# An edge loop in steps of twelve chunks instead of eight, worked in triples, with the product kept in PSUM

**Profiler page.** How to read it: one execution, slowest core, us unless ns; L and a number is a source line. 1 busy time by engine, 2 the same in 40 slices (tenths; PEclk the granted TensorE clock), 3 DMA queues, 4 the chain that set the end, 5 groups by cost and what they waited for, 6 DMA issues and landing times. The chain is left out here.

```text
span 2640.2 us, 66043 instructions
## 1 busy us (share of the span) xinstructions
PE 2359.2 (89%) x18581; PEld 2213.0 (84%) x18581; DVE 2125.5 (81%) x4032; ACT 2023.7 (77%) x5015; POOL 1841.9 (70%) x1726
## 2 busy tenths in 40 slices
PE   5799679999999999999999989899999989999999
PEld 4687478888888888888888888888888888888877
DVE  8987668888888888888888888888888788788877
ACT  5845668888888888888888878788888878788855
POOL 6422577777777777777777777777777777777712
PEclk8699889999999999999999999999999999999999
DMA  9012644444444444444444444444444444444466
GB/s 280 21 56 92 218 115 119 118 120 119 118 119 118 119 119 119 120 118 122 120 120 118 118 115 120 119 119 119 119 121 117 118 115 120 118 118 119 116 192 212
DMA packets 196298, 328.70 MB, mean 125 GB/s; under 512 B 35689, under 2 KB 142581, under 8 KB 196273
## 3 DMA queue, kind: packets, MB, share of 16 engines
q0 software_dynamic: 78864, 219.23, 31.3%
q1 hardware_dynamic: 108813, 101.65, 13.9%
q10 hardware_dynamic: 8596, 7.52, 0.9%
HBM read 287.72 MB, written 40.55 MB: 124 GB/s over the span
## 5 line engine op out<-in xcount | busy, mean ns | idle before, releaser
L813 POOL DMA_INDIRECT hrow<-h_tab,idx x1568 | 1665.7, 1062 | 508.3 <-issue 449.1
L918 PE MATMUL ps_rel<-table,one 128*128 128x258 f32 x12544 | 1646.8, 284 | 34.5 <-ACT one L870 34.4
L918 PEld LDWEIGHTS ps_rel<-table,one 128*128 128x128 f32 x12544 | 1564.1, 190 | 50.5 <-issue 50.5
L991 DVE TENSOR_TENSOR hrow<-ps_rel,hrow 128x514 f32<-128x514 f32 x784 | 539.2, 688 | 409.5 <-DMA hrow<-h_tab,idx 394.5
L859 ACT CAST high<-hrow 128x514 fp32r<-128x514 f32 x784 | 488.4, 623 | 393.3 <-DVE hrow L991 392.6
L933 PE MATMUL ps_sum<-high,member 128*128 128x258 f32 x1568 | 436.5, 299 | 189.8 <-DVE low L995 188.8
L982 DVE TENSOR_SCALAR one<-typ_b,rel_id 128x512 fp32r<-128x512 f16 x1176 | 538.9, 485 | 3.5 <-DMA typ_b<-typ_row 3.5
L849 ACT ACTIVATE member<-iota,place 128x128 fp32r<-128x128 f32 x1568 | 537.7, 390 | 0.0
L995 DVE TENSOR_TENSOR low<-hrow,high 128x514 fp32r<-128x514 f32 x784 | 536.7, 685 | 0.1
L933 PEld LDWEIGHTS ps_sum<-high,member 128*128 128x128 f32 x1568 | 297.2, 190 | 246.7 <-issue 246.0
L933 PE MATMUL ps_sum<-low,member 128*128 128x258 f32 x1568 | 410.0, 282 | 0.0
(11 more groups left out here) (126 smaller groups left out, 1146.1 us busy)
## 6 DMA issues: line engine op xcount, KB each, us to landing
typ_b<-typ_row SPq DMA_DIRECT2D x392, 128.0 KB, 3.1
hrow<-h_tab,idx POOLq DMA_INDIRECT x1568
base_out<-work SPq DMA_DIRECT2D x49, 256.0 KB, 2.2
acc<-in_x SPq DMA_DIRECT2D x6, 1792.0 KB, 14.9
h_tab<-acc SPq DMA_DIRECT2D x9, 899.5 KB, 5.4
row<-base_out SPq DMA_DIRECT2D x14, 512.0 KB, 4.1
out<-done_row POOLq DMA_DIRECT2D x14, 512.0 KB, 4.7
row<-base_out SPq DMA_DIRECT2D x14, 384.0 KB, 3.6
```

The costliest lines, as they stand in the source:

```text
L813: nc.gpsimd.indirect_dma_start(rows, None, dram[table], bass.IndirectOffsetOnAxis(ap=index, axis=0)).then_inc(landed, 16)
L918: mm = nc.tensor.matmul(ps_rel[q % 2][:, c, 0:z.DM], one[:, g, k, ((q % 2) * 2 + c) * P:((q % 2) * 2 + c + 1) * P], t["table"][:, k, a, :] ...
L991: nc.vector.tensor_tensor(rows, ps_rel[q % 2][:, :, 0:z.DX], rows, ALU.mult).then_inc(msg_ready[q], 1)
```

**Starting point.**

- median of 3 runs: 2644.46 us
- the profiled execution: 2641.88 us, its span 2640.2 us
- busy, whole span: PE 89%, weight loads 84%, DVE 81%, ACT 77%, POOL 70%
- busy from 1000 to 2000 us: PE 915.0, DVE 816.7, ACT 810.8, POOL 765.4 us
- granted clock, 1000 to 2000 us: 1.00
- L995 DVE low, x784: 685 ns each
- L982 DVE one, x1176: 485 ns each
- L859 ACT high, x784: 623 ns each
- longest waits from 500 to 2500 us: DVE multiply for the gather 363.1 us, ACT copy for the multiply 358.4 us, PE add for the difference 172.4 us

**Reference program.**

```python
m = clifford_linear(h_src * r_uv, msg_w, msg_b)          # h_src = h[src], r_uv = relation[type]
gate = sigmoid(r_uv @ gate_w.T + gate_b)
m = m * gate[:, :, None]
norm = maximum(deg_src[src] * deg_dst[dst], 1.0) ** (-0.5)
m = m * norm[:, None, None]
h_agg = segment_sum(m, dst, num_segments=num_nodes)
h_out = clifford_linear(h_hc + h_agg, upd_w, upd_b)
# before it: h = maximum(layernorm(x), 0); after it: x + h_out
```

**Change tried.** The loop takes steps of twelve chunks: four triples, two groups of six. hrow, member and the landing semaphores get a second buffer for odd steps; a gather waits for the multiply two steps back. ps_rel has three banks in each of its two buffers; the product is written there instead of into hrow, and relate(q) waits for the difference of triple q - 2. The place one-hots of a group move from ScalarE (two Abs and one Relu per pair) to one VectorE tensor_tensor per group. Of the type one-hots, VectorE makes tile 0 with a tensor_tensor and ScalarE tiles 1 to 3 with three Abs and one Relu over all three; before, VectorE made tiles 0 to 2 with tensor_scalar and ScalarE tile 3. iota becomes fp16. The last step has only the one triple that holds edges, so 1,563 chunks are worked instead of 1,568. The counting of source degrees keeps its padded list of NT * COUNT columns under the name FLAT. The path for inputs whose groups span more than 128 nodes changes in its buffer indices only.

```diff
-BODY = 8
+GRP = 6
+BODY = 12
 COUNT = 16
...
-        assert self.PER * self.NT == self.CH and self.PER == COUNT and 0 < self.FULL < P and self.KT > 1
+        assert self.FLAT * P >= e and self.STEPS > 4 and 0 < self.FULL < P and self.KT > 1
 def prepare(nc, z, io, dram, t):
...
-        PAIRS = BODY // 2
+        TRI = 3
+        QS = BODY // TRI
         L = z.STEPS - 1
-        hrow = sb("hrow", [P, BODY, z.DX], F32)
+        TAIL = -(-(-(-z.E // P) - L * BODY) // TRI)
+        hrow = sb("hrow", [P, 2, BODY, z.DX], F32)
         high = sb("high", [P, BODY, z.DM], F32R)
         low = sb("low", [P, BODY, z.DM], F32R)
-        member = sb("member", [P, BODY, WIN], F32R)
+        member = sb("member", [P, 2, BODY, WIN], F32R)
         typ_b = sb("typ_b", [P, 2, GRP * P], F16)
...
-        ps_rel = [ctx.enter_context(nc.psum_tensor(f"ps_rel{n}", [P, 2, 512], F32)) for n in range(2)]
+        ps_rel = [ctx.enter_context(nc.psum_tensor(f"ps_rel{n}", [P, TRI, 512], F32)) for n in range(2)]
...
+        HALF = (z.STEPS - 2) // 2
         def over_steps(eng, step):
-            step(0, 0, True, False)
-            with eng.Fori(0, (L - 1) // 2) as j:
-                step(2 * j + 1, 1, False, False)
-                step(2 * j + 2, 0, False, False)
-            step(L, L % 2, False, True)
+            for n in range(2):
+                step(n, n, n // 2)
+            with eng.Fori(1, HALF) as j:
+                for n in range(2):
+                    step(2 * j + n, n, j)
+            for n in range(2 * HALF, z.STEPS):
+                step(n, n % 2, n // 2)
+        def live(i):
+            return TAIL if isinstance(i, int) and i == L else QS
+        def exists(i, q=0):
+            return not isinstance(i, int) or (i <= L and q < live(i))
         def places(q):
-            return slice(2 * q, 2 * q + 2)
+            return slice(TRI * q, TRI * q + TRI)
         def with_step(q, i):
-            return q % PAIRS, i + 1 + q // PAIRS
+            return q % QS, i + 1 + q // QS
...
-                    def step(i, odd, first, last):
...
+                    def step(i, odd, before):
+                        for q in range(live(i)):
+                            if q % 2 == 0:
+                                pool.wait_ge(idx_ready[q // 2], i + 1)
+                            at_least(pool, msg_ready[q], i - 1)
+                            hold(pool, passed[0])
+                            for k in range(TRI * q, TRI * q + TRI):
+                                gather(hrow[:, odd, k, :], "h_tab", idx[:, odd, k // GRP, k % GRP:k % GRP + 1], h_in[odd][q])
...
-                    def indices(i, odd, g):
-                        for q in range(2 * g, 2 * g + 2):
-                            at_least(act, h_in[q], 32 * (i - 1))
+                    def indices(i, g):
+                        odd = i % 2 if isinstance(i, int) else g_odd[0]
                         nc.scalar.copy(idx[:, odd, g, :], t["src16"][:, ds(i * BODY + g * GRP, GRP)]).then_inc(idx_ready[g], 1)
-                    def members(i, q):
...
+                    g_odd = [0]
                     def split(i, q):
                         at_least(act, summed[q], i)
                         act.wait_ge(msg_ready[q], i + 1)
-                        nc.scalar.copy(high[:, places(q), 0:z.DX], hrow[:, 2 * q:2 * q + 2, :]).then_inc(high_ready[q], 1)
-                    def last_distances(i, g):
+                        nc.scalar.copy(high[:, places(q), 0:z.DX], ps_rel[q % 2][:, :, 0:z.DX]).then_inc(high_ready[q], 1)
+                    def distances(i, g):
                         act.wait_ge(typ_in[g], 16 * i + 16)
                         at_least(act, rel_ready[2 * g + 1], i)
-                        nc.scalar.activation(one[:, g, z.KT - 1, :], typ_b[:, g, :], ACT.Abs,
...
+                        for k in range(1, z.KT):
+                            last = nc.scalar.activation(one[:, g, k, :], typ_b[:, g, :], ACT.Abs,
+                                                        bias=t["rel_id"][:, k:k + 1], scale=-1.0)
+                        last.then_inc(type_off[g], 1)
+                    def onehots(i, g):
+                        act.wait_ge(type_off[g], i + 1)
+                        part = one[:, g, 1:z.KT, :]
+                        nc.scalar.activation(part, part.bitcast(F32), ACT.Relu, bias=1.0, scale=-1.0).then_inc(one_ready[g], 1)
+                    def step(i, odd, before):
+                        g_odd[0] = odd
                         split(i, 0)
-                        last_onehots(i, 1)
...
+                        if exists(i, 2):
+                            onehots(i, 1)
+                        if exists(i, 1):
+                            split(i, 1)
+                        if exists(i + 2):
+                            indices(i + 2, 0)
+                        if exists(i + 1):
+                            distances(i + 1, 0)
+                        if exists(i, 2):
+                            split(i, 2)
+                        if exists(i + 1):
+                            onehots(i + 1, 0)
+                        if exists(i, 3):
+                            split(i, 3)
+                        if exists(i + 2, 2):
+                            indices(i + 2, 1)
+                        if exists(i + 1, 2):
+                            distances(i + 1, 1)
+                    for n in range(2):
+                        for g in range(2):
+                            indices(n, g)
+                    distances(0, 0)
+                    onehots(0, 0)
+                    distances(0, 1)
                     over_steps(act, step)
...
+                            pe.wait_ge(one_first[g], i + 1)
                             pe.wait_ge(one_ready[g], i + 1)
-                            pe.wait_ge(one_last[g], i + 1)
                         r, n = with_step(q - 2, i)
-                        at_least(pe, msg_ready[r], n)
-                        for c in range(2):
+                        at_least(pe, low_ready[r], n)
+                        for c in range(TRI):
                             for k in range(z.KT):
                                 for a in range(2):
-                                    mm = nc.tensor.matmul(
-                                        ps_rel[q % 2][:, c, 0:z.DM],
-                                        one[:, g, k, ((q % 2) * 2 + c) * P:((q % 2) * 2 + c + 1) * P],
-                                        t["table"][:, k, a, :], start=(k == 0 and a == 0), stop=(k == z.KT - 1 and a == 1))
+                                    col = ((q % 2) * TRI + c) * P
+                                    mm = nc.tensor.matmul(ps_rel[q % 2][:, c, 0:z.DM], one[:, g, k, col:col + P],
+                                                          t["table"][:, k, a, :], start=(k == 0 and a == 0),
+                                                          stop=(k == z.KT - 1 and a == 1))
                         mm.then_inc(rel_ready[q], 1)
-                    def add(i, q):
+                    def add(i, q, odd):
                         g = q // 2
+                        if q % 2 == 0:
+                            pe.wait_ge(member_ready[g], i + 1)
+                            at_least(pe, added[g], 2 * i)
                         pe.wait_ge(high_ready[q], i + 1)
                         pe.wait_ge(low_ready[q], i + 1)
-                        if q % 2 == 0:
-                            at_least(pe, added[g], 2 * i)
-                        for c in range(2):
+                        final = q % 2 == 1 or not exists(i, q + 1)
+                        for c in range(TRI):
                             for a, half in enumerate((high, low)):
-                                mm = nc.tensor.matmul(ps_sum[g][:, 0:z.DM], member[:, 2 * q + c, :], half[:, 2 * q + c, :],
+                                mm = nc.tensor.matmul(ps_sum[g][:, 0:z.DM], member[:, odd, TRI * q + c, :],
+                                                      half[:, TRI * q + c, :],
                                                       start=(q % 2 == 0 and c == 0 and a == 0),
-                                                      stop=(q % 2 == 1 and c == 1 and a == 1))
+                                                      stop=(final and c == TRI - 1 and a == 1))
                         mm.then_inc(summed[q], 1)
-                    def step(i, odd, first, last):
...
+                    def step(i, odd, before):
+                        first = isinstance(i, int) and i == 0
+                        for q in range(QS):
+                            if exists(i, q):
+                                relate(i, q)
+                            if q < 2:
+                                if not first:
+                                    add(i - 1, q + 2, 1 - odd)
+                            elif exists(i, q - 2):
+                                add(i, q - 2, odd)
...
-                    def onehots(i, g, tiles):
...
+                    def first_types(i, g):
```

(137 more changed lines are left out.)

54 lines of the change are left out of this document (9 added, 45 removed).

**Outcome.** The kernel now needs 2.6% less time.

The changed kernel takes 2573.9 us (median of 4 runs, 2572.8 to 2574.7) against 2644.4 us before: a ratio of 0.9735, with a 95% interval of 0.9718 to 0.9752. It is faster, by 70.5 us.

What follows compares the result with a forecast made beforehand. The prediction took the edge loop to be bound by Pool's gathers: 1.28 us for 1,563 chunks is 2,001 us, 170 less than 2,171, so 2644 - 170 = 2474, rounded up to 2480 us, between 2410 and 2595.

Steps and rivals of the forecast that it cites:

- Pool sets the pace at 1.25 us per chunk: Edge loop: a median gather of 947 ns, with neighbours 0.30 us apart, makes Pool the slowest engine at 1.25 us per chunk.
- The long gathers go with the tensor_scalar comparisons: Edge loop: removing the tensor_scalar comparisons also removes the long gathers beside them, so gathers take 947 ns, not 1,062.
- The second row buffer lets Pool run ahead: Edge loop: two row buffers and the product in PSUM let Pool run a step ahead; no separate size given.
- 1.28 instead of 1.25 us, because everything else is busy: Edge loop: jitter, with all other engines over 80% busy, raises Pool's 1.25 to 1.28 us per chunk, 2,001 us for 1,563.
- The other engines' terms: Edge loop, work per chunk: TensorE 1.20 us, VectorE 1.18 us (7.05 us per group of six), ScalarE 1.04 us.
- The way to the other side, a longer ring through two PSUM buffers: Edge loop: multiply, copy, difference before TensorE's refill keep VectorE 18% idle; 1.44 us per chunk, 2724 us; chance of slower 0.10.
- Nothing moves outside the loop: Before and after the edge loop: no change in time, so only the loop's 170 us come off 2644 us.
- the case that gathers keep their mean: Edge loop: gathers stay at 1.06 us on average, the loop takes 2,107 us and the kernel 2580 us; no separate chance.

**Why the forecast of 2480 us was too low.**

The kernel became faster, 2573.9 us instead of 2644.4, because Pool's row gathers pace the edge loop and the change shortened Pool's time there by 66 us: 31.2 us because fewer gathers are lengthened, 30.1 us of gaps between gathers, 4.7 us for five gathers less. It did not become 170 us faster because two new VectorE instructions with both operands in SBUF (the comparisons that make the type and the place one-hots) still lengthen the gathers that start during them, by 151 us in all. With one operand of each read from PSUM, and the same instructions on VectorE otherwise, the kernel took 2424.65 us. "Excess" is what gathers take above 947 ns, the median gather of the kernel before; the "difference" is VectorE's subtraction that makes the low part.

- **Pool sets the pace at 1.25 us per chunk.** The first half held: 1,562 of 1,563 gathers of the changed kernel start 0.305 us after the one before, with no wait for anybody. 0.946 + 0.305 us is 1.25 us, but the measured pace is 1.347 us, because the mean gather takes 1,043 ns.
- **The long gathers go with the tensor_scalar comparisons.** This is the step that failed: the prediction let the long gathers go with the tensor_scalar comparisons and put what the new instructions do to a gather at nothing. It had seen long gathers beside such comparisons in the timeline and took that neighbour for the whole cause. In the kernel before, the excess of 182.6 us was made up of 102.5 us at gathers that started during the difference (both operands in SBUF) and 78.5 us at the tensor_scalar. The change cured the first, by leaving the product in PSUM, and replaced the second by two tensor_tensor that do nearly twice its harm: 101 us at the type comparison, 50 us at the places. With the product back in SBUF alone the time was 2639.6 us, all the gain lost, with 63.6 us more excess and a loop 63.6 us longer. With the type comparison alone back as tensor_scalar the time was 2529.1 us, faster than the change, with an excess of 107.2 us. The loop took 2104.8 us and not 2,001: the 151 us, less the 47 us that the prediction had allowed for jitter (0.03 us for each of 1,563 chunks).
- **The second row buffer lets Pool run ahead.** It does, but it isn't needed in the changed kernel: with the old wait put back (a gather waits for the difference one step back) the time was 2568.1 us and Pool's idle time the same 478 us. In the kernel before, a second buffer alone gave 2594.0 us: 28 us of idle time and 23 us of excess less. So these 28 us of waits went with the second buffer in steps of eight, and in steps of twelve they stay away even under the old wait. The single parts don't add up to the whole, since each also shifts which gathers meet a VectorE instruction.
- **1.28 instead of 1.25 us, because everything else is busy.** There is no such jitter; the 0.03 us were a guess. Without long gathers, in the kernel with the PSUM operands, the pace was 1.250 us.
- **The other engines' terms.** VectorE was put at 7.05 us per group of six; its means add up to 6.71 us (two multiplies of 0.965, two differences of 0.961, comparisons of 0.952 and 0.948 and two accumulates of 0.479 us). ScalarE was put at 1.04 us per chunk; its means add up to 1.12 us (two copies of 0.798, three Abs of 0.930, a Relu of 2.132 and 0.198 us of indices, over six), but neighbours overlap, and it was busy for 757.4 us over 743 chunks, 1.02 us each. TensorE's 1.20 us was right: with a third of the gathers left out it ran without a pause at 1.206 us per chunk.
- **The way to the other side, a longer ring through two PSUM buffers.** It never bound: in that same run, with Pool out of the way, the loop went at TensorE's own pace. That VectorE is idle 22% of the time in the changed kernel is Pool's slowness, seen from VectorE.
- **Nothing moves outside the loop.** Held within 1.5 us.
- The prediction also priced the case that gathers keep their mean, at 2580 us. The 2573.9 us lie close to it, in part by luck: its loop of 2,107 us counted 0.286 us for a gap (449 us over 1,568 gathers, leaving out the gaps that the profile books as waits for others), where a gap is 0.305 us, and the mean gather fell by as much, from 1,062 to 1,043 ns. With the full gap this case would have come to 2610 us. The case stood there as the lesser one, without a reading of what makes a gather long. That could have been read from the kernel before: of the 269 gathers that start during the difference 230 are long and of the 399 during the tensor_scalar 328, of the 153 during the accumulate none.

The Trainium skill, in "SBUF — State Buffer", section "Who interferes with whom", says that a VectorE instruction with two SBUF inputs contends with a GpSimd instruction that reads SBUF, and that one with at most one SBUF input, outside the two-port modes, doesn't. These traces agree: 409 of the 410 long gathers of the changed kernel start at a two-SBUF-input instruction, and with one operand of each moved to PSUM one long gather is left, the loop's first. The gather's row names idx, its index column in SBUF, among what it reads; no run isolates that this is the read that is held up. The same section says of VectorE's two-port modes that whichever of the two issues first gets the shared ports for the whole instruction, while the other is blocked. For the tensor_tensor with two SBUF inputs these traces show that only if it starts first: the type comparison of the changed kernel, started 0.10 us after a gather that ran for 0.85 us more, took its usual 0.95 us, and so did the gather; the longest type comparison of the run took 1,021 ns.

**What to carry to other kernels.**

Where Pool issues the gathers and paces the loop, count for each VectorE instruction beside it how many operands lie in SBUF, a tensor_scalar's included; moving one of two to PSUM cost VectorE nothing here (944 and 948 ns against 952 and 948) and was worth 149 us, twice the whole change. Before a long instruction is blamed on a neighbour, set all starts of that kind against what ran at that moment or began soon after, and look for the neighbours at which none is long. A gain forecast from removing one kind of instruction must also price the kind that replaces it.

**What the runs showed of the hardware that was not expected.**

- A gather that is held up ends a fixed time after the VectorE instruction's end: 819 ns in the median over the 409 of the changed kernel, 815 to 822 ns from the tenth to the ninetieth percentile. Against a tensor_tensor only its start is sensitive: of the changed kernel's gathers that had begun at least 0.05 us before the type comparison, and during no comparison, none of 111 is long.
- The gap between two gathers that wait for nothing is 0.305 us in every kernel, and a wait that ends within it costs nothing, although the profile books it as a wait (61 us in the changed kernel with the old wait for the step before put back, where the idle time stayed 478 us).
- A tensor_scalar and a gather hold each other up in more ways. In the kernel with the type comparison as tensor_scalar, 50 gathers that had begun 0.25 to 0.46 us before it were lengthened and ended 0.12 us after it. And the tensor_scalar itself, 0.61 us in the median, took over 0.64 us 39 times and up to 0.84 us: 35 of these began while a gather ran and ended 0.38 us after that gather's end.
